# One batch prepared ahead of the heads, first layers and projections in three rounded passes, biases added behind PSUM

## The diff under test

It does four things. The loads are ordered by first use, and only batch 0 is prepared ahead of the steps; the other batches, the folded weights and the split of later pairs' weights are placed inside steps -3 to 3. The first layers of block 2 and the projections of block 3 are done as high x high + low x high + high x low in the rounded type, with weights and inputs split beforehand. The biases b2 and bo, before a product with ones on PE, are added by VectorE as it evacuates. VectorE also takes over the routing mask and most of the normalisation of rows from GpSimd.

```diff
@@ sync
-            load_pairs(0, 2, wqk0_in)
-            sp.dma_start(x_sb[:, NT:], x_view[:, NT:]).then_inc(x_in, 16)
+            load_pairs(0, 2)
+            load_rope(0)
+            load_rope(1)
+            load_rows(1)
             sp.dma_start(mask[:], t["mask"]).then_inc(mask_in, 16)
-            sp.dma_start(wvu[:], t["wvu"]).then_inc(wv_in, 16)
-            sp.dma_start(wot[:], t["wot"]).then_inc(wv_in, 16)
...
-            load_pairs(2, PAIRS, wqk_in)
...
-            for at in range(-FRONT, 0):
+            for at in range(-FRONT, 4):
                 step(Step(at))
+                if at == -3:
+                    load_rows(2)
+                    load_pairs(2, 3)
+                elif at == -2:
+                    load_rows(3)
+                    load_pairs(3, 4)
+                    sp.dma_start(wvu[:], t["wvu"]).then_inc(wv_in, 16)
+                    sp.dma_start(wot[:], t["wot"]).then_inc(wv_in, 16)
+                elif at < 3:
+                    load_pairs(at + 5, at + 6)
...
-            at = 0
+            at = 4
@@ gpsimd
+                if m.at in (-3, -2):
+                    c = m.at + 5
+                    inv_std(c + 1, ln1_vareps[:, c], ln1_rstd[:, c])
+                if -2 <= m.at <= 3:
+                    weights_low(m.at + 4)
...
+                if W1_AT <= m.at < W1_AT + NMLP:
+                    i = m.at - W1_AT
+                    pool.wait_ge(w1_hi_done, i + 1)
+                    nc.gpsimd.tensor_tensor(w1_lo[:, i], w1[:, i], w1_hi[:, i].bitcast(F32),
+                                            ALU.subtract).then_inc(w1_lo_done, 1)
...
-            by_expert(0)
-            residual(ROWS_A[3], 3, x_added)
-            normed(ROWS_A[3] + 1, 3)
+            second_high(0)
+            power(ROWS_A[3])
+            power(ROWS_A[3] + 1)
             weights_split()
             for c in range(1, B):
-                by_expert(c)
-                residual(ROWS_B[c - 1], c - 1, x_added)
-                normed(ROWS_B[c - 1] + 1, c - 1)
+                power(ROWS_B[c - 1])
+                second_high(c)
+                power(ROWS_B[c - 1] + 1)
@@ vector
+            def mlp_low(c):
+
+                dve.wait_ge(xa_hi, c + 1)
+                if c:
+                    dve.wait_ge(hid_ps, NMLP * HC * c)
+                V.tensor_tensor(xs_lo[0][:], bank[0][:], xs_hi[0][:].bitcast(F32), ALU.subtract).then_inc(xa_lo, 1)
+
+            def expert_low(c):
+                dve.wait_ge(e0_hi, c + 1)
...
+                V.tensor_tensor(xs_lo[1][:], bank[0][:], xs_hi[1][:].bitcast(F32), ALU.subtract).then_inc(e0_lo, 1)
+                dve.drain()
+                V.tensor_tensor(xs_lo[2][:], xs_lo[0][:].bitcast(F32), xs_lo[1][:].bitcast(F32),
+                                ALU.subtract).then_inc(e1_lo, 1)
...
+            def mlp_output(n, c):
+                dve.wait_ge(mlp_ps, c + 1)
+                V.tensor_tensor(y_sb[:, c], bank[7][:], b2_all[:].rearrange("p i d -> p (i d)"), ALU.add).then_inc(mlp_out, 1)
+                dve.drain()
+                y_stats(n, c)
...
+            def rows(n, c):
+
+                centred_rows(n, lambda i: yv[:, i], lambda i: y_sb[:, c, i * D:(i + 1) * D])
+                dve.drain()
+                xs = x_sb[:, NT * c:NT * c + NT]
+                V.tensor_tensor(xs, yv[:], xs, ALU.add).then_inc(x_added, 1)
+                dve.drain()
+                row_stats(n + 1, lambda i: x_sb[:, NT * c + i])
+                centred_rows(n + 1, lambda i: xns[:, NT * c + i], lambda i: x_sb[:, NT * c + i])
...
             choose(1)
-            dve.wait_ge(mlp_out, 1)
-            y_stats(ROWS_B[0], 0)
-            x_stats(ROWS_B[0] + 1, 0, 5)
+            mlp_output(ROWS_B[0], 0)
+            expert_low(1)
+            rows(ROWS_B[0], 0)
+            mlp_low(2)
+            feature_low(0)
             weigh_values(0)
@@ scalar
                 A.copy(xT[:], bank[0][:]).then_inc(xa_done, 1)
+                A.copy(xs_hi[0][:], bank[0][:]).then_inc(xa_hi, 1)
...
-            def mlp_output(c):
-                act.wait_ge(mlp_ps, c + 1)
-                A.copy(y_sb[:, c], bank[7][:]).then_inc(mlp_out, 1)
@@ tensor
             def step(m):
                 if m.exists(3):
                     project(m, 3, 0)
+                if m.at == -2:
+                    latents(1)
+                elif m.at == -1:
+                    latents_transposed(2)
+                    x_transposed(3)
+                elif m.at == 0:
+                    fold(1)
...
+                if m.at == -3:
+                    latents_transposed(0)
+                    x_transposed(1)
+                elif m.at == -2:
+                    latents_transposed(1)
+                    x_transposed(2)
+                elif m.at == -1:
+                    latents(3)
...
-                    mm(bank[2 + k % 4][:], w1[:, m, k % HC * P:(k % HC + 1) * P], (xT, xT_e[0], xT_e[1])[m][:],
-                       start=True, stop=True).then_inc(hid_ps, 1)
...
+                    mm(out, w1_hi[:, m, at], xs_hi[m][:], start=True, stop=False)
+                    mm(out, w1_lo[:, m, at], xs_hi[m][:], start=False, stop=False)
+                    if k % HC == 0:
+                        pe.wait_ge((xa_lo, e0_lo, e1_lo)[m], c + 1)
+                    mm(out, w1_hi[:, m, at], xs_lo[m][:], start=False, stop=True).then_inc(hid_ps, 1)
...
-                mm(bank[7][:], ones[:], b2[:], start=True, stop=False, skip_group_check=True)
...
-                mm(bank[6][:], wqkvo[:, i], xT_b[:], start=True, stop=True).then_inc(qkv_ps, 1)
+                mm(bank[6][:], wqkv_hi[:, i], xb_hi[:], start=True, stop=False)
+                mm(bank[6][:], wqkv_lo[:, i], xb_hi[:], start=False, stop=False)
+                if i == 0:
+                    pe.wait_ge(xb_low, c + 1)
+                mm(bank[6][:], wqkv_hi[:, i], xb_lo[:], start=False, stop=True).then_inc(qkv_ps, 1)
```

More of the change, by code:

```diff
@@ L139, in two_layers @@
         xT = sb("xT", [P, S], scope=late)
-        xT_e = [sb(f"xT_e{i}", [P, S], scope=late) for i in range(2)]
+        xs_hi = [sb(f"xs_hi{i}", [P, S], F32R, late) for i in range(NMLP)]
+        xs_lo = [sb(f"xs_lo{i}", [P, S], F32R, late) for i in range(NMLP)]
+        yv = sb("yv", [P, NT, D], scope=late)
+        b2_sum = sb("b2_sum", [P, D], scope=late)
+        b2_all = sb("b2_all", [P, NT, D], scope=late)
+        bo_all = sb("bo_all", [P, NT, D], scope=late)
+        wqkv_hi = sb("wqkv_hi", [D, 3, D], F32R, late)
+        wqkv_lo = sb("wqkv_lo", [D, 3, D], F32R, late)
         xT_hi = sb("xT_hi", [P, S], F32R, late)
@@ L176, in two_layers @@
         score_ps = [banks[:, 2:4], banks[:, 4:6]]
-        xt_ps, latT_ps, fold_ps = bank[2], bank[3], bank[4:6]
-        x0_in, x_in, wkd_in, wqk0_in, wqk_in, rope_in, wv_in, ident_in, mask_in = (sem(n) for n in (
-            "x0_in", "x_in", "wkd_in", "wqk0_in", "wqk_in", "rope_in", "wv_in", "ident_in", "mask_in"))
+        xt_ps, lat_ps, latT_ps, fold_ps = bank[6], bank[7], bank[6], bank[7]
+        x_in = [sem(f"x_in{c}") for c in range(B)]
+        wqk_in = [sem(f"wqk_in{h}") for h in range(1, PAIRS)]
+        wkd_in, wv_in, ident_in, mask_in = (sem(n) for n in ("wkd_in", "wv_in", "ident_in", "mask_in"))
+        rope_in = [sem(f"rope_in{i}") for i in range(2)]
         late_in = sem("late_in")
@@ L202, in two_layers @@
         late_set = sem("late_set")
[L203 to L206, removed]
+        xa_ps, xa_done, xa_hi, xa_lo, xe_ps, xb_ps, xb_done, xb_low, xc_ps, xc_done = (sem(n) for n in (
+            "xa_ps", "xa_done", "xa_hi", "xa_lo", "xe_ps", "xb_ps", "xb_done", "xb_low", "xc_ps", "xc_done"))
+        gate_ps, xm_done, e0_hi, e0_lo, e1_hi, e1_lo = (sem(n) for n in (
+            "gate_ps", "xm_done", "e0_hi", "e0_lo", "e1_hi", "e1_lo"))
+        gate_read = sem("gate_read")
+        w1_hi_done, w1_lo_done = sem("w1_hi_done"), sem("w1_lo_done")
         hid_ps, hid_done, mlp_ps, mlp_out = sem("hid_ps"), sem("hid_done"), sem("mlp_ps"), sem("mlp_out")
@@ L289, in _, with load_rows, load_pairs, load_rope @@
             x_view = t["x"].rearrange("(n p) d -> p n d", p=P)
-            sp.dma_start(x_sb[:, 0:NT], x_view[:, 0:NT]).then_inc(x0_in, 16)
+            wqk_view = t["wqk"].rearrange("h p n -> p h n")
+            def load_rows(c):
+                at = slice(NT * c, NT * (c + 1))
+                sp.dma_start(x_sb[:, at], x_view[:, at]).then_inc(x_in[c], 16)
+            def load_pairs(first, last):
+                for i in range(2):
+                    sp.dma_start(wqk_raw[:, first:last, i * P:(i + 1) * P],
+                                 wqk_view[:, first:last, 2 * i * P:(2 * i + 1) * P]).then_inc(wqk_in[last - 2], 16)
+            def load_rope(i):
+                for u in range(2):
+                    for f in range(2):
+                        sp.dma_start(rope[bass.ds(HD * u + f, HD // 2, step=2), 2 * i:2 * i + 2],
```

(175 more changed lines are left out.)

200 lines of the change are left out of this document (89 added, 111 removed).

## What the kernel has to compute

```python
# block 1: attention, 16 heads of 64, latent of 64
q = rope(x @ wq.T); lat = x @ w_kv_down.T
k = rope(lat @ w_k_up.T); v = lat @ w_v_up.T
out = softmax(causal(q @ k.T / 8)) @ v @ wo.T
# block 2: a shared MLP and 2 routed ones (top 1), 128 -> 512 -> 128
#   tokens of the other expert enter as zeros, so every bias counts for every token
h = relu(einsum(masked x, w1) + b1); routed = (h @ w2 + b2).sum(experts)
out = routed + relu(x @ sw1 + sb1) @ sw2 + sb2
# block 3: q, k = exp(-(x @ W + b)**2 / 2); v = x @ Wv + bv
out = (sum over 8 of q * k) * v @ Wo + bo
# block 4: 16 experts of 64 (top 2) and a gated MLP of 256
out = moe(x) + (silu(x @ sfc1.T) * (x @ sfc2.T)) @ sfc3.T
```

## Baseline

| What | Value |
|---|---|
| Median of 3 runs | 612.51 us (612.18 to 612.74) |
| Profiled execution, its span | 611.34 us, 609.5 us |
| PE busy | 563.0 us (92%) |
| DVE, ACT, POOL busy | 329.0, 333.2, 373.7 us |
| Chain that ended last: PE | 59% |
| Chain that ended last: POOL, DVE, DMA | 18%, 7%, 6% |
| Bytes moved by DMA | 26.53 MB |

### Profiler output for the unedited kernel

One profiled execution on the slowest core, in us unless ns is written; L12 is line 12 of the kernel. 1 busy time (PEld: TensorE's weight loads), 2 busy tenths in 40 slices (PEclk: granted clock), 3 DMA queues, 4 the chain that ended last, 5 costly groups with the idle time before them and its releaser, 6 DMA issues.

```text
span 609.5 us, 10278 instructions
## 1 busy us (share of the span) xinstructions
PE 563.0 (92%) x3612; PEld 384.6 (63%) x3612; DVE 329.0 (54%) x907; ACT 333.2 (55%) x845; POOL 373.7 (61%) x515
## 2 busy tenths in 40 slices
PE   2858999999999999999999999899999989999994
PEld 1524556566656666565666566575757577869874
DVE  4536665757775668666576754202012136656743
ACT  2415666676766676666766666446262635462340
POOL 4215757566987667895768884275358684646622
PEclk9998999999999999999999999999999999999998
DMA  8311232222111111111111110000000000000001
GB/s 202 87 53 52 88 122 91 92 75 70 53 53 54 44 61 43 62 36 70 35 52 53 53 53 1 1 1 1 1 1 1 0 1 2 1 1 19 19 0 35
DMA packets 19340, 26.53 MB, mean 44 GB/s; under 512 B 3220, under 2 KB 10004, under 8 KB 19032
## 3 DMA queue, kind: packets, MB, share of 16 engines
q1 hardware_dynamic: 19288, 25.86, 13.1%
HBM read 8.03 MB, written 1.05 MB: 15 GB/s over the span
## 4 chain that ended last, share of the span: by engine, by line
PE 59%; POOL 18%; DVE 7%; DMA 6%; issue 5%; ACT 3%; DVEq 1%; SPq 1%; POOLq 0%; ACTq 0%
PE banks L1192 10%; PE banks L1023 10%; PE banks L1030 9%; PE banks L1069 8%; DMA rope_s<-rope_b 5%; POOL probs L407 5%; PE banks L1214 3%; POOL yc L416 3%; POOL xns L416 3%; PE banks L1080 3%; POOL k_rot L399 3%; PE banks L1238 2%; DVE rope_b L578 2%; PE banks L1012 2%; POOL x_sb L429 1%
## 5 line engine op out<-in xcount | busy, mean ns | idle before, releaser
L819 ACT ACTIVATE probs<-banks,negmax 128x512 f32<-128x512 f32 (+3 forms) x256 | 132.2, 525 | 65.4 <-DVE negmax L584 62.7
L407 POOL TENSOR_SCALAR probs<-probs,recip 128x512 f32<-128x512 f32 (+3 forms) x256 | 132.9, 535 | 51.8 <-DVE recip L590 51.7
L584 DVE TENSOR_REDUCE negmax<-banks 128x2 f32<-128x1024 f32 (+3 forms) x128 | 102.3, 820 | 61.8 <-PE banks L1023 61.7
L1030 PEld LDWEIGHTS banks<-ident,probs 128*128 128x128 f32 x640 | 69.1, 141 | 68.4 <-issue 39.3
L1030 PE MATMUL banks<-ident,probs 128*128 128x128 f32 x640 | 97.6, 283 | 5.8 <-POOL probs L407 4.2
L1023 PE MATMUL banks<-k_rot,q_rot 64*128 64x256 f32 (+3 forms) x512 | 96.7, 476 | 2.9 <-POOL k_rot L399 2.9
L1069 PE MATMUL banks<-pt,lat_tok 128*64 128x256 f32 (+3 forms) x512 | 76.0, 439 | 0.0
L399 POOL TENSOR_TENSOR q_rot<-rope_a,rope_s 128x512 f32<-128x512 f32 x32 | 40.8, 1275 | 49.6 <-DMA rope_s<-rope_b 49.5
L375 POOL TENSOR_TENSOR rstd<-vareps,minus_half 128x4 f32<-128x4 f32 x28 | 28.9, 1033 | 55.8 <-DVE vareps L535 55.6
L830 ACT COPY pt<-banks 128x512 f32<-128x512 f32 x64 | 38.0, 594 | 38.5 <-PE banks L1030 38.5
L578 DVE TENSOR_TENSOR rope_b<-banks,rope 128x512 f32<-128x512 f32 x64 | 44.0, 687 | 17.1 <-PE banks L1001 14.0
(11 more groups left out here) (152 smaller groups left out, 915.3 us busy)
## 6 DMA issues: line engine op xcount, KB each, us to landing
rope_s<-rope_b SPq DMA_DIRECT2D x128, 128.0 KB, 2.0
w<-in_w SPq DMA_DIRECT2D x2, 768.0 KB
rope<-in_rope SPq DMA_DIRECT2D x4, 256.0 KB, 10.4
we<-in_we SPq DMA_DIRECT2D x2, 512.0 KB
out_x<-x_sb SPq DMA_DIRECT2D x4, 256.0 KB, 2.4
x_sb<-in_x SPq DMA_DIRECT2D x1, 768.0 KB, 6.4
wqk_raw<-in_wqk SPq DMA_DIRECT2D x2, 384.0 KB, 11.9
wvu<-in_wvu SPq DMA_DIRECT2D x1, 512.0 KB, 7.4
```

The source lines that it names most:

```text
L407: last = nc.gpsimd.tensor_scalar(cols, cols, recip[:, par, k, u:u + 1], 1.0, ALU.mult, ALU.mult)
L584: V.tensor_reduce(negmax[:, par, k], score_ps[k % 2][:, :, 0:n], AX.X, ALU.max, negate=True).then_inc(max_done, 1)
L819: last = A.activation(probs[par][:, u, query_tile_at(j):query_tile_at(j + 1)], score_ps[k % 2][:, u, 0:P * (j + 1)], ACT.Exp, bias=negmax[ ...
L1030: last = tr(ps[:, at + (j - kt) * P:at + (j - kt + 1) * P], probs[m.parity(ahead)][:, u, query_tile_at(j) + kt * P:query_tile_at(j) + (kt ...
```

## On the chip

The kernel now needs 1.5% less time.

The changed kernel takes 602.97 us (median of four runs, 601.26 to 604.32) against 612.35 us: a ratio of 0.9847, 95% interval 0.9818 to 0.9877. The forecast was 584.5 us. So it is faster, by 9.4 us and not by 28, and the time lies above the range of 575 to 594 us. The profiled execution has a span of 601.9 us.

The account below looks back on a forecast made before the run. PE was taken to bind the kernel, though not wholly, in both stretches the change touches: 612.5 - 12 (start) - 17 (after the heads) + 1 (weight splitting) = 584.5 us, range 575 to 594 us.

Parts of the forecast that it names:

- The start: 12 us saved were forecast: Before the heads: starting the first projection once batch 0 is ready was to save 14.2 us, less 2 us, leaving 12.
- The first two terms: Start of the heads: 23.8 us of delay go, while 16.4 us of PE work move into the heads' first steps.
- The third term: First steps of the heads: PE's idle time there, 6.8 us, was to take moved work.
- Two us for sharing the DMA queue: Start of the heads: 2 us taken off because the exchange of lanes now shares its DMA queue with the weights.
- The late part: 16 us forecast: After the heads: net 17 us saved by cheaper products, biases and row waits, less about 1 us for splitting weights.
- Three rounded passes: First layers and projections: 0.66 us per product against 0.89 us, over 60 products, saving 13.6 us.
- The eight bias products: After the heads: eight bias products on PE at about 0.9 us each go, saving 7 us.
- new waits: After the heads: 5 us taken off for ScalarE's evacuation and extra copies, and low halves waiting in VectorE's queue.
- waits of 4.2 us for rows normalised on GpSimd: After the heads: these waits should shrink as VectorE does most of those rows, saving 1 us.
- Splitting the first-layer weights inside the heads: Inside the heads: this splitting was to cost perhaps 1 us.
- VectorE, feared as a new limit: Every batch: PE waits for VectorE, and loads hold up lane exchanges, giving 616 us; held unlikely, slower given chance 0.03.

## Afterwards

### Why the prediction was wrong

The main cause of the measured outcome: the change has two independent parts with opposite signs. The late part (rounded passes, biases on VectorE, row work moved) gives 15.2 us: with the old start put back, the kernel took 597.66 us, a ratio of 0.9751. The new start costs 7.5 us: alone on the old kernel it took 620.53 us, a ratio of 1.0122. By ratio the two give 0.9751 x 1.0122 = 0.987, or 604.4 us; 602.97 us were measured (ratio 0.9847, interval 0.9818 to 0.9877).

**The start: 12 us saved were forecast, 7.5 us were lost. This is the step that failed.** The forecast took the 23.8 us by which the heads could start sooner, charged the 16.4 us of TensorE work that moves, and gave back 6.8 us of idle time of TensorE that was to take it. The first two terms were right: the first projection starts at 10.8 us and not at 35.4 us (24.6 us), and from the projection of the first head pair to that of the seventh TensorE is busy for 17.0 us more. The third term failed. TensorE's idle time in that stretch did not fall by 6.8 us, it rose from 9.0 to 24.1 us, by 15.1 us. So 24.6 - 17.0 - 15.1 = -7.5 us stands where the forecast had +14.2 us, less 2 us for the queue.

Idle time grew because the moved work is itself a chain: statistics on VectorE, a power on GpSimd, normalise on VectorE, transpose on TensorE, round on ScalarE, low half on VectorE, latents on TensorE, copies on ScalarE, low half on VectorE, transpose again. The first steps of the heads are a chain over the same four engines. Each engine runs its list in the order written, and TensorE waited 13.4 us in these steps for links of the preparation alone. With the preparation of three batches left out, and the weights split at the head of the step, the kernel took 573.9 us; with the preparation in its place 596.2 us. By ratio it costs 22.4 us inside the steps, of which 10.5 us are work of TensorE and 10.8 us its added idle time up to the seventh pair. The stretch ahead of the heads, with the folding of output weights in it, had taken 23.8 us. That two chains in one list add up is the reading of these numbers; no run laid the same work in another order, other than the split of the weights.

**A cost that the forecast did not have: the place of the split of later pairs' weights.** It stood last in each step of GpSimd, and the projection of the next step needs it. The low weights of pair 2 were done at 40.05 us and TensorE went on at 40.15 us, after 4.3 us of waiting. There were five such waits, 7.8 us together. Moving this split on GpSimd, and the rounding on ScalarE that goes ahead of it, to the head of the step gave 596.16 us, 7.4 us less than the full change by ratio, and none of these waits was left. Together: -23.8 + 22.4 + 7.4 = +6 us. The full change lies 5.9 us above the kernel with the old start put back (ratios 0.9847 and 0.9751), and the new start alone cost 7.5 us.

**Two us for sharing the DMA queue.** The forecast took 2 us off, as the lane exchanges now share their queue with weights. The exchanges took 2.0 us from issue to landing (median) in both kernels. But a load stood behind them: the rows of batch 2 were issued at 17.2 us, behind exchanges, and VectorE waited 2.7 us for them. So it went the other way round: a load waited for the exchanges. No run changed the order of the loads alone, and their share stays open.

**The clock.** The forecast left it out. In the changed kernel the granted clock was 0.50 (1.2 of 2.4 GHz) from 28 to 51 us, where TensorE was busy 15 of 23 us with pauses of up to 4.3 us; the kernel before showed 1.00 there up to 51 us and 0.83 from 50 to 60 us. But the kernel before was no quicker up to 41 us: its passes of 512 columns started 0.43 us apart at 36 us and at 40 us, the low rate. Filler products in the pauses brought the clock to 1.00 and 0.84 in the two stretches, and the time to 600.9 us, a ratio of 0.9787 against 0.9847, which is not clear of noise. With the split moved to the head of the step, four runs with mean clocks of 0.987, 0.971, 0.985 and 0.976 took 595.8, 595.6, 597.9 and 596.6 us: the lowest clock went with the lowest time, and the full change at 0.971 took 603.7 us. So nothing shows the clock as the main cause. As the record can read 1.00 where the passes are at the low rate, what the clock costs stays open.

**The late part: 16 us forecast (17 less 1 for splitting weights in the heads), 15.2 us measured.** The sum came out near, but by luck: three terms were off, and their errors offset each other. Three rounded passes were priced at 0.66 us from the distance between two unlike products; in the first layers they take 0.70 us against 0.89 us in full precision. At each change of input there are small stops, so the layer of a batch fell from 11.05 to 9.73 us: four batches give 5.3 us, and 12 projections at 0.19 us would give 2.3 us (an estimate), where the forecast had 13.6 us together. The eight bias products did go, about 7 us. In the other direction, new waits were priced at 5 us and came to 2.7 us, part of which is already in the 9.73 us, and the waits of 4.2 us for rows normalised on GpSimd, priced at 1 us, went wholly. Splitting the first-layer weights inside the heads, priced at 1 us, left no mark: from the seventh pair to the last both kernels take 261 us. VectorE, feared as a new limit, is busy 120 of 197 us in this part and TensorE hardly waits for it. The Trainium skill, page "FP8 and Floating Point Precision", section "TensorE Precision Notes", says that true FP32 is four passes through the array. The traces agree: 0.89 us is four times 0.22 us, and dropping the low-by-low pass is what the change gains here.

### What to carry to other kernels

Before idle time of an engine is counted on to take moved work, look whether that work needs the engines whose links make the idle time, as it did here; in a ramp, where TensorE is idle for links of other engines, price moved work by the waits of its chain as well as by its busy time (here 10.8 us and 10.5 us). Put work that the next step needs (here the split of the next pair's weights) at the head of every engine's list, and look, for each item, at what stands in front of it. Where a change has two parts that touch different stretches, time them apart: the late part alone is faster than both together.

### What the runs showed of the hardware

- The same small chore (a rounding on ScalarE and a split on GpSimd) at the end or at the head of six steps made 7.4 us of difference, though the split is 0.8 us long and GpSimd was busy for 41.8 of 91.6 us there.
- The busy time of a group overlaps with that of its neighbours. The three groups of passes in the first layers sum to 20.1 + 19.0 + 19.4 = 58.5 us, the full-precision ones before to 15.4 + 28.5 = 43.9 us, and yet the layer got shorter. The distance between starts is the price, not the group's column:

```profile
L1370 PE MATMUL banks<-xs_hi,w_hi 128*128 128x512 f32 x48 | 20.1, 418 | 0.5
L1374 PE MATMUL banks<-xs_lo,w_hi 128*128 128x512 f32 x48 | 19.4, 404 | 0.5 <-DVE xs_lo L729 0.3
L1371 PE MATMUL banks<-xs_hi,w_lo 128*128 128x512 f32 x48 | 19.0, 395 | 0.0
```

- At the very start the granted clock reads 1.00 while passes of 512 columns start 0.43 us apart, twice the 0.22 us of later; so the column alone doesn't tell the rate there. In the kernel before they are as far apart at 36 us, where the column reads 1.00 too. The first two lines are of the changed kernel, the last two of the one before:

```profile
18.89 0.63 PE L1122 MATMUL banks<-xt_lo,w_hi 128*128 128x512 f32 x1
19.32 0.63 PE L1123 MATMUL banks<-xt_hi,w_lo 128*128 128x512 f32 x1
...
36.02 0.63 PE L1000 MATMUL banks<-xt_lo,w_hi 128*128 128x512 f32 x1
36.45 0.63 PE L1001 MATMUL banks<-xt_hi,w_lo 128*128 128x512 f32 x1
```

The Trainium skill, page "TensorE: Matmul & The Clock Gate", section "Wait — 56ns, not 53.3ns?", gives 426.7 ns between such starts at the low clock and 215.7 ns at the high one. The first agrees with the 0.43 us here; in the first layers the passes are 0.233 us apart at a granted clock of 1.00, a little above the second, and the measured number is the one that set the gain.

- Normalising a tile of 128x128 takes 0.80 us on GpSimd and 0.34 us on VectorE (the medians of the two groups in the changed kernel; single ones on VectorE took up to 2.4 us). The waits of TensorE for rows from GpSimd, 4.2 us before, were gone.
